# Expert weights through the adjacency's ring in a graph-and-experts layer on eight cores

### Which function is being tuned?

```python
def reference(x, adj, item_feat, W_item, b_item, W_user, b_user, Wg, bg, bias, W1, b1, W2, b2):
    # x 10000x128, adj 10000x10000, item_feat 10000x128, all float32
    h = item_feat @ W_item.T + b_item
    x = x + relu(adj @ h + (layernorm(x) @ W_user.T + b_user))
    f = layernorm(x)
    gate_logits = f @ Wg + bg + bias                       # 8 experts
    topk_vals, topk_idx = top_k(gate_logits, 2)
    topk_w = softmax(topk_vals)
    combine = (one_hot(topk_idx, 8) * topk_w[..., None]).sum(axis=1)
    hid = relu(einsum('td,edh->teh', f, W1) + b1)          # W1 8x128x256
    y = einsum('teh,ehd->ted', hid, W2) + b2               # W2 8x256x128
    return x + einsum('ted,te->td', y, combine)
```

### What does the change do?

Weights are packed into four pieces of 512 KB, each with a quarter of W1 and the same quarter of W2, and loaded into places 20, 22, 24 and 26 of the adjacency's ring, that is, between the first chunks of block 1 (block 0 has chunks 0 to 19). One ScalarE and one GpSimd instruction now split a piece. A place that held weights is free once the piece is split and folded. The waits that guarded the two old buffers go, and the fold of b1 ends in one sum rather than two. Two adjacency chunks (14 and 85) get their low part from GpSimd instead of VectorE. All order tables are different; the diff shows those of the loads, of the item side and of the weights, and the table of which high and low parts of the hidden units VectorE takes. In the core below, the first lines of `LOAD_ADJ` are indexed by chunk before and by ring place after.

```diff
-ADJ_LOW_BY_POOL = ()
+ADJ_LOW_BY_POOL = (14, 85)
...
-W_PIECES = 8
+W_PIECES = 4
+
+W_BEFORE = [20, 22, 24, 26]
+PLACE_OF_CHUNK = [c + sum(first <= c for first in W_BEFORE) for c in range(CH)]
+PLACE_OF_W = [first + i for i, first in enumerate(W_BEFORE)]
+PLACES = CH + W_PIECES
...
-LOAD_ITEM = [-22, -9, -9, -8, -8, -8, -8, -7, -4, 10, 10, 10, 10, 20, 29, 36, 42, 42, 42, 48]
-LOAD_ADJ = [-24, -23, 4, 8, 8, 8, 8, 14, 14, 14, 27, 27, 27, 27, 39, 56, 56, 56, 56, 56, 56, 56, 56, 56, 56,
-    61, 61, 101, 101, 101, 108, 108, 108, 108, 109, 109, 111, 112, 113, 115, 126, 126, 129, 129, 129, 129,
-    129, 130, 130, 136, 148, 151, 151, 157, 168, 168, 169, 169, 170, 170, 177, 177, 179, 182, 191, 191, 191,
-    194, 194, 194, 200, 206, 220, 220, 220, 220, 224, 233, 233, 233, 233, 233, 233, 233, 233, 233, 233, 233,
...
-LOAD_X_FIRST = 6
-LOAD_SMALLS = -22
-H_MADE = [-23, -23, -23, -23, -23, -21, -6, -5, 10, 13, 24, 25, 26, 28, 31, 32, 45, 54, 54, 60]
-H_FULL = [-24, -21, -21, -6, -4, -3, -2, 9, 14, 19, 20, 21, 21, 31, 44, 45, 49, 52, 57, 61]
-H_HIGH = [-23, -21, -19, -19, -15, -9, -8, 6, 6, 6, 16, 17, 22, 25, 35, 38, 45, 57, 57, 57]
...
+LOAD_ITEM = [-24, -24, -18, -18, -18, 5, 5, 6, 6, 6, 12, 12, 15, 15, 37, 37, 37, 37, 42, 51]
+LOAD_ADJ = [-24, -2, 23, 27, 27, 29, 30, 30, 31, 31, 31, 31, 41, 46, 46, 47, 47, 47, 51, 65, 65, 65, 65, 65,
+    65, 65, 74, 74, 74, 107, 109, 127, 127, 127, 127, 135, 135, 135, 135, 135, 148, 149, 153, 153, 154, 154,
...
+LOAD_X_FIRST = -14
+LOAD_SMALLS = 1
+H_MADE = [-24, -24, -24, -24, -24, -24, -24, -24, -24, -18, 12, 15, 27, 31, 40, 41, 44, 52, 55, 57]
+H_FULL = [-24, -21, -20, -20, -20, -17, -15, -9, -9, 11, 11, 11, 15, 26, 26, 32, 32, 39, 47, 54]
+H_HIGH = [-24, -24, -24, -24, -24, -24, -24, -24, -16, -14, 1, 4, 23, 27, 27, 31, 33, 37, 40, 40]
+H_LOW = [-24, -20, -20, -20, -17, -17, -1, 0, 12, 16, 17, 17, 26, 31, 36, 41, 46, 57, 57, 58]
...
-W_LOAD = [11, 30, 41, 78, 79, 115, 115, 132]
-W_SPLIT = [17, 28, 31, 77, 90, 114, 114, 129]
-W_LOW = [68, 68, 75, 79, 82, 91, 94, 114]
-FOLD = [31, 94, 111, 132]
-B2_FIRST = 81
-B2_LAST = 127
...
+W_SPLIT = [43, 62, 70, 75]
+W_LOW = [49, 60, 78, 79]
+FOLD = [74, 76, 85, 86]
+B2_LAST = 89
...
-HIGH_BY_VECTOR = [(1, 2, 3, 8, 10, 11, 12), (4, 14, 15), (10,)]
-LOW_BY_VECTOR = [(), (0, 1, 3), (3, 5, 7, 10)]
+HIGH_BY_VECTOR = [(), (4, 14), (5, 9, 10)]
+LOW_BY_VECTOR = [(), (2, 5), (1, 9, 10, 12, 15)]
...
-        w_raw = [x1T[:, 1, :], xT_sb[:, :]] * (W_PIECES // 2)
+        w_raw = [raw[:, p % RING, :].rearrange("p (k n) -> p k n", k=2) for p in PLACE_OF_W]
...
+        def wait_for_place(engine, p):
+
+            if p >= RING and p - RING in PLACE_OF_W:
+                engine.wait_ge(w_lo_made, PLACE_OF_W.index(p - RING) + 1)
+                engine.wait_ge(w_folded, PLACE_OF_W.index(p - RING) + 1)
+            elif p >= RING:
+                engine.wait_ge(*adj_low_of(PLACE_OF_CHUNK.index(p - RING)))
+
+        def loaded(p):
+
+            return raw_loaded[p % RING], 16 * (p // RING + 1)
...
             def load_adj(c):
                 b, t, n = CHUNKS[c]
                 w = WIDTHS[b]
-                if c >= RING:
-
-                    sp.wait_ge(*adj_low_of(c - RING))
-                sp.dma_start(raw[:, c % RING, 0:n * w], adjT[b][t // (SLOT_COLS // w), :, 0:n * w])\
-                  .then_inc(raw_loaded[c % RING], 16)
+                p = PLACE_OF_CHUNK[c]
+                wait_for_place(sp, p)
+                sp.dma_start(raw[:, p % RING, 0:n * w], adjT[b][t // (SLOT_COLS // w), :, 0:n * w])\
+                  .then_inc(raw_loaded[p % RING], 16)
...
             def load_w(i):
-                if i == 0:
-
-                    sp.wait_ge(select_made, 1)
-                if i == 3:
-
-                    sp.wait_ge(x1_ready, 1)
-                if i >= 2:
-
-                    sp.wait_ge(w_lo_made, i - 1)
-                if i >= 2 and i % 2 == 1:
-                    sp.wait_ge(w_folded, i // 2)
-                sp.dma_start(w_raw[i], (w1, w2)[i % 2][i // 2]).then_inc(w_loaded[i], 16)
+                wait_for_place(sp, PLACE_OF_W[i])
+                sp.dma_start(raw[:, PLACE_OF_W[i] % RING, :], w[i]).then_inc(raw_loaded[PLACE_OF_W[i] % RING], 16)
 
...
-                for c in range(CH):
-                    if s == LOAD_ADJ[c]:
-                        load_adj(c)
+                for p in range(PLACES):
+                    if s == LOAD_ADJ[p]:
+                        if p in PLACE_OF_W:
+                            load_w(PLACE_OF_W.index(p))
+                        else:
+                            load_adj(PLACE_OF_CHUNK.index(p))
                 if s == LOAD_SMALLS:
                     sp.dma_start(cst[:, :], consts).then_inc(const_loaded, 16)
                     sp.dma_start(select_raw, selector).then_inc(select_loaded, 16)
                     sp.dma_start(b2_raw, b2_rows).then_inc(b2_loaded, 16)
-                for i in range(W_PIECES):
-                    if s == W_LOAD[i]:
-                        load_w(i)
                 for b in range(BLOCKS):
...
             def layer1(b, k):
                 w = WIDTHS[b]
                 if b == 0:
-                    pe.wait_ge(w_lo_made, 2 * (k * P // QUARTER) + 1)
+                    pe.wait_ge(w_lo_made, k * P // QUARTER + 1)
...
 
             def fold(j):
 
-                i = 2 * j + 1
-                pe.wait_ge(w_loaded[i], 16)
+                pe.wait_ge(*loaded(PLACE_OF_W[j]))
                 if j == 0:
                     pe.wait_ge(fold_ready, 1)
-                if j == 1:
 
                     pe.wait_ge(h_lo_made, GROUPS)
-                total = (turn_b if j == 0 else y)[0:CR, 0:D]
-                per = HC // 4
+                per = HC // W_PIECES
                 for c in range(per):
-                    mm = pe.matmul(total, b1_fold[:, j * per + c, :], w_raw[i][:, c * D:(c + 1) * D],
-                                   start=(j <= 1 and c == 0), stop=(j in (0, 3) and c == per - 1))
+                    mm = pe.matmul(y[0:CR, 0:D], b1_fold[:, j * per + c, :], w_raw[j][:, 1, c * D:(c + 1) * D],
+                                   start=(j == 0 and c == 0), stop=(j == W_PIECES - 1 and c == per - 1))
                 mm.then_inc(w_folded, 1)
 
             def layer2(b, k):
...
             def w_hi_part(i):
-                act.wait_ge(w_loaded[i], 16)
-                copy((w1_hi, w2_hi)[i % 2][:, quarter(i // 2)], w_raw[i]).then_inc(w_hi_made, 1)
+                act.wait_ge(*loaded(PLACE_OF_W[i]))
+                copy(w_hi[:, :, quarter(i)], w_raw[i]).then_inc(w_hi_made, 1)
...
             def w_lo_part(i):
                 pool.wait_ge(w_hi_made, i + 1)
-                pool.tensor_tensor((w1_lo, w2_lo)[i % 2][:, quarter(i // 2)], w_raw[i],
-                                   (w1_hi, w2_hi)[i % 2][:, quarter(i // 2)], ALU.subtract).then_inc(w_lo_made, 1)
+                pool.tensor_tensor(w_lo[:, :, quarter(i)], w_raw[i], w_hi[:, :, quarter(i)],
+                                   ALU.subtract).then_inc(w_lo_made, 1)
...
-            def b2_first():
-
+            def b2_last():
                 dve.wait_ge(b2_loaded, 16)
-                dve.wait_ge(w_folded, 1)
-                dve.tensor_tensor(b2_raw, turn_b[0:CR, 0:D], b2_raw, ALU.add).then_inc(b2_steps, 1)
-
-            def b2_last():
-                dve.wait_ge(w_folded, W_PIECES // 2)
+                dve.wait_ge(w_folded, W_PIECES)
+                dve.tensor_tensor(b2_raw, y[0:CR, 0:D], b2_raw, ALU.add).then_inc(b2_steps, 1)
                 dve.wait_ge(b2_steps, 1)
-                dve.tensor_tensor(b2_raw, y[0:CR, 0:D], b2_raw, ALU.add).then_inc(b2_steps, 1)
-                dve.wait_ge(b2_steps, 2)
...
-        "w1": quarters(a["L0_ffn_W1"].reshape(E, D, HC, PER).transpose(1, 2, 0, 3).reshape(D, HC * P)),
-        "w2": quarters(a["L0_ffn_W2"].reshape(E, HC, PER, D).transpose(0, 2, 1, 3).reshape(P, HC * D)),
+        "w": np.stack([quarters(a["L0_ffn_W1"].reshape(E, D, HC, PER).transpose(1, 2, 0, 3).reshape(D, HC * P)),
+                       quarters(a["L0_ffn_W2"].reshape(E, HC, PER, D).transpose(0, 2, 1, 3).reshape(P, HC * D))],
+                      axis=2).reshape(W_PIECES, P, 2 * QUARTER),
```

More of the change, by code:

```diff
@@ L87 @@
-H_LOW = [-8, -8, -5, -4, -1, 2, 12, 17, 19, 29, 29, 29, 31, 31, 49, 50, 50, 63, 64, 68]
-HI_AT = [-23, -14, -10, -9, -9, -7, -7, -5, 13, 19, 20, 27, 30, 33, 33, 46, 46, 46, 54, 57, 58, 58, 58, 63,
[4 rows of a table removed]
-LO_AT = [-2, -2, -2, -2, -2, -1, 7, 20, 29, 30, 43, 43, 45, 45, 45, 51, 51, 59, 62, 64, 65, 69, 73, 93, 93,
[4 rows of a table removed]
+LOAD_ITEM = [-24, -24, -18, -18, -18, 5, 5, 6, 6, 6, 12, 12, 15, 15, 37, 37, 37, 37, 42, 51]
+LOAD_ADJ = [-24, -2, 23, 27, 27, 29, 30, 30, 31, 31, 31, 31, 41, 46, 46, 47, 47, 47, 51, 65, 65, 65, 65, 65,
[4 rows of a table added]
@@ new lines @@
+LOAD_X_FIRST = -14
[4 more added lines that the diff above has]
+H_LOW = [-24, -20, -20, -20, -17, -17, -1, 0, 12, 16, 17, 17, 26, 31, 36, 41, 46, 57, 57, 58]
```

(83 more changed lines are left out.)

### Where does the old version spend its time?

One profiled execution on the slowest core, in us unless ns is written; L12 is line 12 of the kernel. 1 busy time (PEld: TensorE's weight loads), 2 busy tenths in 40 slices (PEclk: granted clock), 3 DMA queues, 4 the chain that ended last, 5 costly groups with the idle time before them and its releaser, 6 DMA issues.

```text
span 258.6 us, 3817 instructions; the slowest of 8 cores (252.3 to 258.6 us)
## 1 busy us (share of the span) xinstructions
PE 232.7 (90%) x1268; PEld 199.2 (77%) x1268; DVE 212.2 (82%) x381; ACT 148.9 (58%) x204; POOL 79.2 (31%) x60
## 2 busy tenths in 40 slices
PE   0488895899988999998999989999999999999995
PEld 0477794699966788885888868888888888877883
DVE  1169959589979898979969999998899877988981
ACT  1049246476748476385697476875985632426440
POOL 0000201210012030244370257600072007947883
PEclk9999999599997999999999999999999999999999
DMA  6996998998789998998997999689899900000101
GB/s 143 290 310 197 304 303 290 281 319 279 221 275 272 307 375 244 283 347 227 355 323 201 303 320 322 210 288 325 307 266 311 341 8 1 1 4 0 40 0 40
DMA packets 19873, 59.74 MB, mean 231 GB/s; under 512 B 2263, under 2 KB 3604, under 8 KB 19854
## 3 DMA queue, kind: packets, MB, share of 16 engines
q1 hardware_dynamic: 19854, 59.50, 73.0%
HBM read 58.85 MB, written 0.64 MB: 230 GB/s over the span
## 4 chain that ended last, share of the span: by engine, by line
PE 62%; DVE 15%; DMA 12%; issue 4%; ACT 2%; POOL 1%; SPq 1%; DVEq 0%; ACTq 0%
PE acc L474 14%; PE acc L476 14%; PE acc L475 14%; DMA raw<-adjT_dram 9%; DVE adj_lo L832 6%; PE hid L488 3%; DMA items<-itemT_dram 3%; PE hid L474 3%; PE hid L476 3%; PE hid L475 2%; DVE hid L847 2%; DVE h_lo L858 2%; PE y L474 2%; PE y L476 1%; PE y L475 1%
## 5 line engine op out<-in xcount | busy, mean ns | idle before, releaser
L656 ACT ACTIVATE adj_hi<-raw 128x1000 fp32r<-128x1000 f32 (+1 forms) x115 | 109.4, 972 | 44.9 <-DMA raw<-adjT_dram 29.2
L832 DVE TENSOR_TENSOR adj_lo<-raw,adj_hi 128x1000 fp32r<-128x1000 f32 x98 | 117.9, 1231 | 15.3 <-ACT adj_hi L656 8.1
L474 PE MATMUL acc<-adj_hi,h_hi 128*128 128x500 f32 (+1 forms) x234 | 86.1, 368 | 2.4 <-ACT h_hi L656 1.2
L476 PE MATMUL acc<-adj_hi,h_lo 128*128 128x500 f32 (+1 forms) x234 | 83.0, 355 | 0.0
L475 PE MATMUL acc<-adj_lo,h_hi 128*128 128x500 f32 (+1 forms) x234 | 83.0, 355 | 0.0
L776 POOL TENSOR_TENSOR hid_lo<-hid_sb,hid_hi 128x250 fp32r<-128x250 f32 (+1 forms) x29 | 38.6, 1343 | 73.0 <-ACT hid_hi L656 41.2
L474 PEld LDWEIGHTS acc<-adj_hi,h_hi 128*128 128x128 f32 x234 | 44.7, 191 | 9.7 <-issue 2.5
L476 PEld LDWEIGHTS acc<-adj_hi,h_lo 128*128 128x128 f32 x234 | 44.6, 191 | 6.0
L475 PEld LDWEIGHTS acc<-adj_lo,h_hi 128*128 128x128 f32 x234 | 44.8, 191 | 4.6
L488 PE MATMUL hid<-x1T,items 128*128 128x128 f32 x120 | 19.2, 319 | 16.6 <-DMA items<-itemT_dram 10.2
L488 PEld LDWEIGHTS hid<-x1T,items 128*128 128x128 f32 x120 | 17.4, 227 | 17.8 <-issue 10.1
(11 more groups left out here) (127 smaller groups left out, 277.1 us busy)
## 6 DMA issues: line engine op xcount, KB each, us to landing
raw<-adjT_dram SPq DMA_DIRECT2D x97, 500.0 KB, 6.5
items<-itemT_dram SPq DMA_DIRECT2D x19, 256.0 KB, 7.8
x1T<-w_dram SPq DMA_DIRECT2D x4, 256.0 KB, 6.2
xT_sb<-w_dram SPq DMA_DIRECT2D x4, 256.0 KB, 4.6
raw<-adjT_dram SPq DMA_DIRECT2D x2, 250.0 KB, 5.3
x_rows<-x_dram SPq DMA_DIRECT2D x2, 224.0 KB
raw<-adjT_dram SPq DMA_DIRECT2D x1, 375.0 KB, 5.0
outT_dram<-x1T SPq DMA_DIRECT2D x3, 125.0 KB, 1.8
```

The lines of the kernel that those rows point to most:

```text
L474: pe.matmul(out, hi, m_hi, start=start, stop=False)
L476: return pe.matmul(out, lo, m_hi, start=False, stop=stop)
L656: return act.activation(out, in_, ACT.Copy)
L832: last = dve.tensor_tensor(adj_lo[:, c % LO_RING, 0:n], raw[:, c % RING, 0:n], adj_hi[:, c % HI_RING, 0:n], ALU.subtract)
```

### What were the times without the change?

| | before |
|---|---|
| time, median of 3 (lowest, highest) | 262.91 us (260.28, 263.02) |
| profiled execution: time; span of its slowest core | 260.43 us; 258.6 us |
| spans of the eight cores | 252.3 to 258.6 us |
| mean granted clock of the slowest core | 0.978 |
| busy: TensorE, VectorE, ScalarE, GpSimd | 232.7, 212.2, 148.9, 79.2 us |
| bytes moved, mean rate over the span | 59.74 MB, 231 GB/s |
| chain that ended last: TensorE, VectorE, DMA | 62%, 15%, 12% |

### What did the forecast say?

The prediction took TensorE as the bound, nearly full from 80 us on, so only the opening and the turn to block 1 counted. -3.5 - 3.7 + 3 is about -4 us: 262.9 becomes 258.8 us, range 252.5 to 265.5.

### Did it help?

Run time went down by 0.98%.

The changed kernel takes 259.52 us (median of 20, lowest 258.16), the kernel before 262.16 us (median of 20). The ratio is 0.9902, with a 95% interval of 0.9877 to 0.9928: 2.6 us faster. In a later comparison the ratio was 0.9857 (0.9815 to 0.9899).

A forecast was written before the change was run, and what follows sets the result against it.

The forecast's parts named there:

- Which stretch can change: Whole kernel: TensorE busy 138.1 of the 140 us from 80 us on, so only what comes earlier can change the time.
- First item: Opening of block 0: first item load no longer behind 1.0 MB of adjacency, 3.5 us less.
- Second loss: At 40 to 55 us: 4.1 us idle and 3.4 us of lower clock, half expected back, 3.7 us less.
- The boundary: Turn from block 0 to block 1: 1.25 MB more queued, ring places held until the fold; 3 us more.
- The strongest way to the other side: Start of block 1: weight places starve it, two chunk loads late by 6.5 us each, 269 us; slower: chance 0.23.

### Why was the prediction right in time and off in its terms?

**The measured outcome and its main cause.** The kernel became 2.6 us faster, 262.16 to 259.52 us, because the new order of block 0 gains more than the weights in the adjacency's ring, with the rest of the change, cost. With the opening put back to the old order and all else left as changed, the kernel was slower than before (262.86 against 260.23 us, ratio 1.0071, interval 1.0036 to 1.0106); with both parts it was 1.0% faster. So by the ratios the opening is worth about 4.4 us, the rest of the change costs 1.9 (2.6 by the medians), and 2.5 us remain. Within that rest the weights in the ring were not taken apart from the later orders and the shares of the engines. The forecast of 258.8 us, in a range of 252.5 to 265.5, had the direction and was 0.7 us below the measured time.

**Which stretch can change.** The prediction took TensorE to be full from 80 us on, so that only the opening and the boundary count. Seen over all cores this held: TensorE's idle time and time lost to a lower clock between 100 and 160 us were 1.1 us before and 0.5 us after, and from 160 to 220 us none. The stretch that matters reached to 95 us in the changed kernel, not to 80.

**First item, forecast 3.5 us.** The first load of items no longer stands behind 1.0 MB of adjacency, and the prediction took the time of that 1.0 MB as gained. The first item matmul came at 9.7 us before and 5.2 us after on the slowest cores, 4.5 us earlier. But a start is not a gain until the work behind it is there. After its first items TensorE had to wait for more of them (1.6 us on the slowest core) and for adjacency (2.6 us): in 0 to 20 us the mean idle time over the cores fell from 11.1 to 8.6 us only, and 0.7 us went to a lower clock, which the kernel before did not lose there. The net is 1.8 us, and 1.5 in a second pair of traces. The step that failed is the one that took an earlier first load for an equal gain.

**Second loss, forecast 3.7 us.** The prediction expected half of a loss at 40 to 55 us back. On the slowest cores all but 0.4 of its 7.5 us went (idle 4.1 to 0.4 us, granted clock 0.77 to 1.00). But the slowest core before lost more there than any other: as a mean over the cores, 40 to 60 us lost 4.4 us before and 0.9 after. Some came up again in front of it: in 20 to 40 us the mean loss rose from 3.4 to 4.2 us, and on the slowest core TensorE was idle for 4.4 us at 15 to 30 us (3.5 before), with a granted clock of 0.66 in the last 5 us. Together, 20 to 60 us lost 7.8 us before and 5.0 after: 2.8 us. With the first term, 4.7 us instead of the 7.2 forecast.

**The boundary, forecast 3 us.** Its mechanism was right and its size was not. Between 60 and 100 us the loss rose from 4.0 to 9.1 us, and in a second pair of traces from 4.1 to 8.3: 4 to 5 us. The prediction named 1.25 MB more in a busy queue first. By the issue times on all cores it is 1.5 MB more: the kernel before issued two pieces of 256 KB at 70 to 75 us, beside three at 24 to 47 us and three after 90 us, and the changed kernel all four of its 512 KB at 52 to 72 us. With the weight loads cut to an eighth, 1.75 MB less, the loss there was still 6.6 us, and the time (ratio 0.9830, interval 0.9761 to 0.9899) isn't clearly below that of the whole change. So by the traces bytes account for 1.7 to 2.5 us of the loss. The other 2.6 us (6.6 against 4.0) stay when the bytes go. They fit what the prediction named second, that each piece holds a place of the ring, but they were not measured apart from the new order of the slots there, so that this is their cause is argued and not shown. The path that frees a place is long: rounding on ScalarE 1.05 us, the split on GpSimd 2.42 us, where the split of an adjacency chunk on VectorE takes 1.25 us, and then the fold on TensorE. The load for that place was issued at 79.0 us and landed at 87.1, and TensorE stood in 85 to 90 us for 2.5 us. That a held place stops the loads behind it was shown by lengthening one: with the last fold, and the bias row that needs it, five slots later, the issuing queue waited 8.5 us for it and the DMA engines fell to a share of 0.20 for 5 us. The kernel took 260.15 instead of 256.92 us, but that is not the price of the held place alone: on every core TensorE also waited 1.2 us behind the bias row's steps, and at the boundary it still stood 4.2 to 6.3 us, on the slowest core because ScalarE had still to round the last weight piece before it made the rows that TensorE needed. In the Trainium skill, the page "DMA: Bandwidth & Descriptors" (section "Anatomy of one DMA — SWDGE (gpsimd) path") says that a DMA engine never waits on a semaphore and that such a wait happens in the issuing sequencer before dispatch. These traces agree: it is the issuing queue that waits, 8.5 us at a stretch, and later loads wait behind it.

**The sum.** The forecast added up -3.5 - 3.7 + 3, 4.2 us less. Read from the first pair of traces the terms are -4.7 and +5.0, with -0.6 in 100 to 160 us: -0.3 us, and the mean spans there are indeed 254.9 and 254.6 us. That pair is not a fair one: the traced execution of the kernel before took 260.43 us, 1.7 below its median, and that of the changed kernel 259.54, its median. The second pair gives -5.0 + 4.2 - 1.0 = -1.8 us, and the timed executions -2.6 and -3.5 us. One trace of each is a poor measure of a difference of 1%. The two errors of the forecast do not cancel, they add: it sized the opening about 2.5 us too high and the boundary 1 to 2 us too low, and forecast 4.1 us (262.9 to 258.8) where 2.6 were measured. Against them stand only the 0.6 to 1.0 us in 100 to 160 us, which it did not count. That the time came out within 0.7 us is in part luck: the 262.9 us it started from, the median of three executions, lies 0.7 us above the median of twenty.

**The strongest way to the other side.** It was that two chunk loads of block 1 come late by 6.5 us each, for 269 us. Two holes did appear, 4.4 us at 75 to 80 us and 2.5 us at 85 to 90 us on the slowest core, half of what was feared; between them, at 80 to 85 us, TensorE had work for all 5.0 us.

**What stays open.** The new opening alone, with weights on their old path, was 0.4% faster (interval 0.9917 to 1.0001), less than the 1.7% that it brings with the weights in the ring. One reason is seen: its last item matmul came at 57.3 to 62.0 us over the cores, against 55.2 to 58.1 with the weights moved out of block 0. So moving them also has a gain (with the old opening, 0 to 60 us lost 17.5 us with the weights in the ring and 18.9 and 19.1 without), and the parts are not to be added up. But the one trace of the opening alone lost less (20.9 us up to 160 us, against 23.8 and 22.5 in the changed kernel) than its timed executions would let one expect, as it is the trace of the fastest of ten, and which of the two kernels is the better was not settled.

### What carries over to other kernels?

Before an extra kind of load goes through a ring, follow the path that frees its place: every wait in it is a wait of the loads behind it, and here it was some 4.5 us of work on three engines (1.05 + 2.42 + 1.06) for each place. With seven eighths of the bytes gone, half or more of the added loss at the boundary was still there. It may be better put where the ring runs ahead than where a new stage starts; no run here tried that. And when the first matmul starts earlier, look at what it needs next: here 4.5 us earlier at the start were 1.8 us by 20 us. If one consumer of a late load is moved, look for the others: with the fold moved back, ScalarE's rounding of the same piece held TensorE up instead.

### What did the runs show of the hardware?

A short idle time can cost twice. In the kernel before, on the slowest core, 4.1 us of idle time at 40 to 50 us came with granted clocks of 0.60 and 0.72 in the two windows of 5 us from 45 us on:

```profile
40.00:45.00 5.00, 2.39 (x19) 2.00 (x17) 5.00 (x7) 3.46 (x5) 1.29 (x1) 1.00 0.84 271
45.00:50.00 5.00, 3.50 (x16) 3.02 (x16) 3.41 (x6) 2.04 (x3) 1.64 (x1) 0.60 1.02 313
50.00:55.00 5.00, 5.00 (x32) 4.68 (x31) 2.92 (x4) 3.32 (x6) 1.29 (x1) 0.72 1.00 274
```

In the changed kernel 4.43 us of idle time at 75 to 80 us were followed by 0.68. Between the two levels of 1.2 and 2.4 GHz, that is 3.4 and 1.6 us on top of the idle time. Not every idle time did this: in the kernel before, the 9.7 us at the start were followed by a granted clock of 1.00 up to 15 us.
